# TensorE's place for a state's gather: before or behind the other matmuls of a state step

### Which function is being tuned?

```python
xz = einsum('bhwc,oc->bhwo', x_hwc, in_proj_w); xin, z = split(xz, 2)
xact = silu(depthwise_conv3x3(xin) + conv_b)
xp = x_flat @ x_proj_w.T               # dt_low (12), Bp (16), Cp (16)
delta = softplus(dt_low @ dt_proj_w.T + dt_proj_b)
h = exp(delta * A) * h + (delta * u) * B   # per token, 384 x 16 states
y = sum over states (h * C) + u * D_param
out = (layernorm(y) * ln_g + ln_b) * silu(z)
fused = fuse_w @ (out @ out_proj_w.T) + fuse_b
```

### What does the change do?

The gather moves from the place right behind the spread of C to the end of the step, behind all other TensorE work of the step. The two gathers of the last chunk's final states (n.off == NS) stay where they were. What each gather waits for, and all other engines' programs, are the same.

```diff
                     if A and s == 6:
                         x_proj(n)
-                    if O and s < 2:
+                    if n.off == NS and s < 2:
                         gather_up(n.shift(-1), ST - 2 + s, (n, s))
-                    if S and s == 8:
-                        gather_up(n, "ud", (n, s))
-                    if S and s >= 2:
-                        gather_up(n, s - 2, (n, s))
                     if n.off == NS and s == 2:
                         pe.wait_ge(zpre_set.sem, zpre_set.after(n.shift(-1), "1"))
                         warm_up(10, win_a)
...
                         out(n, s - 14)
                     if n.off == NS and s == 14:
                         out_of_last(n)
+                    if O and n.off < NS and s < 2:
+                        gather_up(n.shift(-1), ST - 2 + s, (n, s))
+                    if S and s == 8:
+                        gather_up(n, "ud", (n, s))
+                    if S and s >= 2:
+                        gather_up(n, s - 2, (n, s))
```

### Where does the old version spend its time?

One profiled execution on the slowest core, in us unless ns is written; L12 is line 12 of the kernel. 1 busy time (PEld: TensorE's weight loads), 2 busy tenths in 40 slices (PEclk: granted clock), 3 DMA queues, 4 the chain that ended last, 5 costly groups with the idle time before them and its releaser, 6 DMA issues. The chain is left out here.

```text
span 749.3 us, 10418 instructions; the slowest of 8 cores (745.5 to 749.3 us)
## 1 busy us (share of the span) xinstructions
PE 629.2 (84%) x3651; PEld 506.5 (68%) x3651; DVE 514.8 (69%) x747; ACT 389.5 (52%) x801; POOL 408.3 (54%) x286
## 2 busy tenths in 40 slices
PE   9987778768876887789667465978999999999998
PEld 6654465447544655566455454658999999999997
DVE  6788777788888888877978989558543343343444
ACT  2746654776477657755775575455441241231243
POOL 3399687859885988588869987348400000000000
PEclk9999889899989998889886779898999999999999
DMA  7346464445654474557556662030000000000000
GB/s 173 56 135 115 73 91 91 90 59 86 101 78 75 80 102 88 72 75 99 82 141 133 140 122 35 1 94 3 1 1 13 13 1 14 13 5 8 13 1 25
DMA packets 38691, 48.64 MB, mean 65 GB/s; under 512 B 7152, under 2 KB 37872, under 8 KB 38384
## 3 DMA queue, kind: packets, MB, share of 16 engines
q1 hardware_dynamic: 35520, 44.36, 33.6%
q10 hardware_dynamic: 3120, 3.62, 1.6%
HBM read 45.90 MB, written 2.06 MB: 64 GB/s over the span
## 5 line engine op out<-in xcount | busy, mean ns | idle before, releaser
L919 POOL TENSOR_TENSOR drive<-du,brow 128x1152 f32<-128x1152 f32 x95 | 251.4, 2647 | 9.3 <-DMA brow<-rows_dram 9.3
L503 PE MATMUL gather<-ident,prod 128*128 128x128 f32 x864 | 128.3, 301 | 97.2 <-DVE prod L1010 66.9
L503 PEld LDWEIGHTS gather<-ident,prod 128*128 128x128 f32 x864 | 108.6, 156 | 129.3 <-issue 102.0
L717 ACT ACTIVATE far<-delta,aneg 128x384 f32<-128x384 f32 x192 | 104.3, 575 | 144.3 <-DVE hst L1019 144.2
L1019 DVE TENSOR_TENSOR_SCAN hst<-far,drive 128x770 f32<-128x770 f32 x96 | 168.4, 1754 | 7.1 <-ACT far L717 7.0
L894 POOL TENSOR_TENSOR prod<-hst,crow 128x384 f32<-128x384 f32 x96 | 89.6, 933 | 83.4 <-DVE hst L1029 46.7
L1010 DVE TENSOR_TENSOR prod<-hst,cps 128x768 f32<-128x768 f32 x96 | 90.4, 942 | 61.4 <-issue 42.7
L1335 POOL TENSOR_SCALAR trs<-tmv 96x3 f32<-96x3 f32 x16 | 6.1, 381 | 194.3 <-DVE tmv L1700 193.9
L1029 DVE TENSOR_TENSOR_SCAN hst<-gather,carry,drive 128x384 f32<-128x384 f32 x80 | 79.6, 995 | 2.2 <-ACT far L717 1.9
L420 PE MATMUL fill<-xin_high,weights 128*128 128x398 f32 x180 | 64.3, 497 | 0.0
L498 PE MATMUL cps<-low,pick_r 128*128 128x384 f32 x96 | 59.4, 619 | 0.0
(11 more groups left out here) (245 smaller groups left out, 1291.6 us busy)
## 6 DMA issues: line engine op xcount, KB each, us to landing
brow<-rows_dram SPq DMA_DIRECT2D x96, 192.0 KB, 4.5
crow<-crows_dram SPq DMA_DIRECT2D x96, 192.0 KB, 4.5
out_dram<-x_a SPq DMA_DIRECT2D x8, 144.0 KB, 1.8
weights<-wmm_dram ACTq DMA_DIRECT2D x1, 1024.0 KB, 8.2
weights<-wkt_dram ACTq DMA_DIRECT2D x1, 1024.0 KB, 8.0
x_a<-x_dram SPq DMA_DIRECT2D x1, 936.0 KB, 8.2
out_dram<-x_b SPq DMA_DIRECT2D x8, 72.0 KB, 2.0
weights<-wmt_dram ACTq DMA_DIRECT2D x1, 512.0 KB, 7.6
```

The lines of the kernel that those rows point to most:

```text
L503: return nc.tensor.matmul(gather_flat[:, bass.ts(b, P)], src[:, b % ND, bass.ts(b // ND, P)], ident[:], is_transpose=True, start=(s == 0 a ...
L717: nc.scalar.activation(decay[m], delta[:, par, m, :], ACT.Exp, scale=aneg[:, m, s:s + 1]).then_inc(decayed.sem, 1)
L919: nc.gpsimd.tensor_tensor(drive[:, t % RING, :, 1:], du[:], brow[:, t % RING, :].unsqueeze(1).broadcast_to([P, ND, TC]), ALU.mult).then_in ...
```

### How long did it take before?

| | |
|---|---|
| time, median of 3 runs | 750.56 us (750.21 to 750.62) |
| profiled execution | 751.09 us, span of its slowest core 749.3 us |
| PE busy | 629.2 us (84%) |
| DVE busy | 514.8 us (69%) |
| ACT busy | 389.5 us (52%) |
| POOL busy | 408.3 us (54%) |
| stretch 50 to 400 us (layer 0), of 70 us each | PE 52.2 to 56.2, DVE 56.1 to 58.5, PE clock 0.88 to 0.93 |

### What happened to the run time?

The edit cost 1.2% of the run time.

The changed kernel takes 759.73 us (median of 4 runs) against 750.38 us, a ratio of 1.0123 with a 95% interval of 1.0103 to 1.0144: 1.2% slower, or 9.3 us.

The account below looks back on a forecast made before the run. No engine was taken as full; VectorE's product often waits for TensorE's spread of C. Three full chunks at +1.1 us, +2.7 in the last two together and -2 in the first gave +4 us: 754.5 us, range 747 to 762.

Parts of the forecast that it names:

- the likeliest side: Whole kernel: slower by over 0.2%, chance 0.62, against 0.25 for faster by over 0.2% and 0.13 for within 0.2%.
- The step that failed: Step 10: z starts only once zpre is taken; the gather now comes behind it, some 1 us itself, plus the wait.
- the change would fill TensorE's idle time ahead of the gather: Layer 0 scan: TensorE idles 84.7 us before the gather until ScalarE writes the next near decay; the change uses that time.
- steps 1 to 4 gain 2.0 us: Convolution steps, needing nothing new from ScalarE: about 2.0 us gained a chunk by using TensorE's idle time before the gather.
- step 7's gain: x_in at step 7 needs nothing new from ScalarE: about 1.5 us gained a chunk.
- step 10 loses by the copies: Step 10: z waits until zpre is taken, the gather comes behind it; most losing steps lose 0.6 to 2 us.
- steps 9, 12, 13 and 15 lose as well: dt2 and z behind delta, transposes behind og, convolution behind the taken output: 0.6 to 2 us lost in most losing steps.
- Both later terms: Scan after the first chunk: +1.1 us in each of three full chunks, +2.7 us in the last two together.
- the 4.4 us that the prediction says: Layer 0 scan before the change: a state takes about 4.4 us, while VectorE needs about 3.45 us.
- The strongest way to the other side: Steps 9 to 15: near decay, not buffers, ends most waits; a quarter of 41 us comes back, 741 us; faster 0.25.

### Why was the prediction wrong in size and right in direction?

The forecast was 754.5 us, +4 us, with 747 to 762 us as range; the kernel took 759.7 us, +9.3 us. Slower was the likeliest side, and the range held it, but the loss was over twice the forecast.

**The main cause.** In each state step TensorE adds an earlier state's products to PSUM with nine transposing matmuls, the gather, and does the step's other matmuls. The timelines show it starting them in the order of the program: in step 10 of the third chunk the gather's last input was written by 230.1 us, and it started at 235.28, behind the third z. At the end of the step the gather stands behind matmuls that wait for a PSUM bank which ScalarE copies out only after the next near decay (the one that the gather itself needs), and VectorE's near scan, the last third of a state's scan, waits for the gather's ninth block: 52.8 us between 60 and 440 us, where it waited 0.2 us before. The kernel loses by this in steps 9 to 11, above all in step 10. With the gather put back to the front in steps 8 to 11 alone it took 732.9 us, 26.8 us less than the changed kernel and 2.4% less than the kernel before. Steps 9 to 11 fell from 110.1 to 77.9 us over the six chunks, and step 8 stayed as it was. With the gather of step 10 alone put back it took 741.6 us. In the changed kernel the other twelve steps gain 21.3 us together, although step 0 alone loses 3.9.

**The step that failed.** The prediction charged each losing step of a full chunk with 0.6 to 2 us, 4.6 us together, and named steps 9 to 13, 15 and 0. Step 10 lost 3.6 us a full chunk in the mean (2.4, 4.9 and 3.5), and step 8, which was put at nothing, lost 2.3 us in each. The other steps named lost almost nothing together, as below. In the sum over the three full chunks the errors partly cancel, in us:

```
                              forecast   measured
steps 1 to 4                    -6.0       -6.4
step 7                          -4.5       -6.4
step 8                           0         +7.0
step 10                       up to +6    +10.8
steps 9, 11, 12, 13, 15, 0    the rest     +1.2
steps named as losing          +13.8      +11.9
steps 5, 6, 14                   0         -0.1
all                             +3.3       +6.0
```

**That the change would fill TensorE's idle time ahead of the gather: right.** That idle time fell from 84.7 to 21.7 us in the stretch from 60 to 440 us.

**That steps 1 to 4 gain 2.0 us and step 7 1.5 us a full chunk: right for steps 1 to 4, and step 7's gain did not last.** Steps 1 to 4 gained 2.0 us in two full chunks and 2.5 in the other; in the third chunk steps 1 and 2 took 7.67 us in place of 9.65. Step 7 took 4.15 us there in place of 6.36. Before, that step ran at a granted clock of 0.55, after at 1.00; the forecast had taken its length for a wait alone. But step 8 behind it went from a clock of 1.00 to 0.73 and from 4.01 to 6.33 us. In the three full chunks steps 7 and 8 together took 31.5 us against 30.9 before: the gain that the forecast counted there was none.

**That step 10 loses by the copies: right in mechanism, its term too small.** Step 10 lost 2.4 us in the chunk that kept TensorE at its full 2.4 GHz, and 4.9 us in the next. The waits were the same in both (1.72 us ahead of the transposes, 0.88 and 0.89 us ahead of the third z), but in the next chunk the third z and the gather ran at 1.2 GHz: from the start of z to that of the gather it took 2.72 us instead of 1.40, and the nine transposes took 2.13 us instead of 1.14. The page "TensorE: Matmul & The Clock Gate" of the Trainium skill, section "What's actually happening", says that the throttled clock is the default and that activity releases it. A run with 19 extra transposes in this step's gaps agrees: its step 10 kept a granted clock of 1.00 in all six chunks. The direct evidence on the wait itself is a run in which only ScalarE's z copy and a 1.16 us exponential changed places: 750.2 us, 9.5 us less than the changed kernel, and 1.19 us less in the one step 10 that had full clock in both.

**That steps 9, 12, 13 and 15 lose as well: wrong.** In the three full chunks steps 12 to 15 took 57.6 us against 58.8 before. The wait for the copies is there (1.34 us ahead of the transposes of step 12 in the third chunk), but before, the product waited for the spread of C in steps 13 and 15 (1.59 and 1.25 us there). Only step 13 grew, by 0.5 us in two chunks, and it shrank by 1.0 us in the other. Step 9 was no clear loss either: 1.4 and 1.6 us less in two full chunks and 0.9 us more in the third. Step 0 did lose as forecast, 1.6 us in each of three chunks, its convolution waiting for the copy of the output.

**Step 8, whose cause is open.** In the changed kernel its second delta projection waits for VectorE to have read x_in's bank (9.7 us in four chunks), and both of the step's gathers stood behind it. But with both gathers put back ahead of it, that wait of 2.44 us in the third chunk was gone and the step still took 32.1 us over the six chunks, at a granted clock of 0.66 in the third; in the run with the gather of step 10 alone put back it took 29.7 us, though its own order was that of the changed kernel.

**Chunk by chunk.** The forecast was -2 us in the first chunk, +3.3 in the three full ones together and +2.7 in the last two. The traces give -1.95, +5.95 (-1.02, +3.26, +3.71) and +3.88 (+5.13, -1.25): 7.9 us between the profiled runs. Both later terms were too small. The first chunk's agreement is luck: step 10 alone lost 4.8 us there, over twice what the forecast allowed a step, and step 13, for which it had no gain, gained 3.3, where the granted clock had been 0.75 before and was 1.00 after.

**A reading.** A state took 4.6 us in the kernel before (436.3 us over 95 stretches), not the 4.4 us that the prediction says; nothing in its sum used it.

**The strongest way to the other side, 741 us,** assumed that copies end few waits in steps 9 to 15. They end the dear ones, in steps 9 to 11; 732.9 us is what the kernel takes once the gather stays in front in steps 8 to 11.

**Is it the clock?** Not the low clock in step 10 alone. With 19 extra transposes in the gaps of step 10 (the output then holds the direct term u*D several times over) its clock stayed at 1.00 and its six stretches took 32.4 us instead of 41.6, yet the kernel took 758.6 us, 1.1 us less, with half clock now in neighbouring steps. The kernel before has such stretches too (0.55 in step 7, 0.72 in step 9 of the third chunk).

What stays open is how the 18.7 us of step 10, and the whole loss, divide between wait and clock. One chunk shows 2.4 us of wait without a clock loss, but filling the gaps moved the low clock and did not remove it. Over the whole scan the profiled core's granted clock was 0.88 before and 0.87 in the changed kernel, 0.90 and 0.92 with the gather ahead in steps 8 to 11 and in step 10 alone, 0.91 with the z copy moved and 0.89 with the extra transposes: every run that was faster than the changed kernel had a higher clock as well, and no run holds the clock fixed.

### What carries over to other kernels?

On an in-order engine, put work whose inputs are ready ahead of work that still waits for a buffer, and decide it step by step: by the two traces the same move gained 21 us in twelve steps and lost 29 us in four, and with these four excepted 15 us of that gain were left. Before such a move, list for each piece of work that is put ahead who frees its buffer, and whether that engine does so before or after the very event that the moved work waits for. A short copy that another engine waits for belongs ahead of a long function that nobody needs yet: that exchange on ScalarE alone was worth 9.5 us. Judge a step together with its neighbours: step 7 gained 6.4 us in three chunks and step 8 lost 7.0.

### What did the runs show of the hardware that was not expected?

In the one step tried, filling the gaps kept the clock up there, but not elsewhere. In the run with the extra transposes step 10 of the third chunk went from a granted clock of 0.64 to 1.00, step 9 from 1.00 to 0.75 and step 13 from 1.00 to 0.76, at a nearly unchanged total (443.6 against 444.2 us).

The wait that keeps block 8 and the near decay apart is needed and was left in all runs. The page "PSUM — Partial Sum Buffer" of the Trainium skill, section "PSUM bank collisions raise a hardware error", says that two engines must not use one bank in the same partitions at the same time; no run here shows such a collision.
